# First mixture: gate and up products from scaled float16 pairs, prepared during linear attention

### What is the reference?

```python
x = _layernorm(x + _L0_attn_ref(x, ...))           # gated linear attention
x = _layernorm(x + _L0_ffn_ref(x, ...))            # the mixture changed here
x = _layernorm(x + _L1_attn_ref(x, ...))
x = _layernorm(x + _L1_ffn_ref(x, ...))

def _swiglu(h, w_gate_up, w_down):                  # w_gate_up: 1536 x 256, w_down: 256 x 768
    gate, up = split(h @ w_gate_up.T, 2)
    return silu(gate) * up @ w_down.T
# _L0_ffn_ref: normed = layernorm(x) * ln_gamma + ln_beta; top 2 of 8 by softmax(normed @ router_w.T)
for e in range(8):
    out = out + comb[:, e, None] * _swiglu(normed, gate_up_w[e], down_w[e])
out = out + _swiglu(normed, shared_gate_up_w, shared_down_w)
```

### What does the change do?

While the linear attention runs, the gate and up weights are loaded in 16 chunks of 128 x 1536, a scale for each chunk is computed from its sum of squares, and each chunk is written back to device memory as a float16 high and a float16 low part. The mixture loads these pairs (as many bytes as the float32 weights had). Each turned tile of x is scaled and split into two float16 parts, and each product of 512 columns is three one-pass products (high x high, high x low, low x high). The inverse scale is applied in the Silu and in the product of the gate. The down product stays in float32.

```diff
@@ gla: the DMA queue
+        weights(0)
         for t in range(9):
+            if t > 0:
+                pairs(2 * t - 1)
+                if t < 8:
+                    weights(2 * t)
             if t < 6:
                 ...
+            if t < 8:
+                pairs(2 * t)
+                weights(2 * t + 1)
@@ gla: ScalarE
+        def high(c):
+            e.wait_ge(S.g_ws, 16 * (c + 1))
+            if c > 0:
+                e.wait_ge(S.g_wst, 32 * c)
+            n = own.act.on(e.activation(WPH[:], WIN[:], ACT.Square, accum_out=K.WSS[:, c:c + 1]))
+            e.wait_ge(own.act.sem, n)
+            n = own.act.on(e.activation(K.WSC[:, c:c + 1], K.WSS[:, c:c + 1], ACT.Ln, bias=K.EPS[:, 3:4], scale=2.0 ** -30))
+            e.wait_ge(own.act.sem, n)
+            n = own.act.on(e.activation(K.WSC[:, c:c + 1], K.WSC[:, c:c + 1], ACT.Exp, scale=-0.5))
+            e.wait_ge(own.act.sem, n)
+            e.activation(WPH[:], WIN[:], ACT.Copy, scale=K.WSC[:, c:c + 1]).then_inc(S.wphi, 1)
                     e.activation(EM[:, h, :], PS[:, kb, :], ACT.Exp, scale=-1.0).then_inc(S.em, 1)
+                high(2 * t)
                 for p in HALF:
                     ...
             if t < 8:
+                high(2 * t + 1)
                 ...
                 for b in QUAD:
@@ gla: VectorE
+        def low(c):
+            e.wait_ge(S.wphi, c + 1)
+            if c > 0:
+                e.wait_ge(S.g_wst, 32 * c)
+            e.scalar_tensor_tensor(out=WPL[:], in0=WIN[:], scalar=K.WSC[:, c:c + 1], in1=WPH[:], op0=ALU.mult, op1=ALU.subtract).then_inc(S.wplo, 1)
                         a.then_inc(S.at, 1)
+            if t < 8:
+                low(2 * t)
             if t > 0:
                 e.wait_ge(S.rs1, u + 1)
                 ...
+                low(2 * t + 1)
                 for b in QUAD:
@@ moe: the DMA queue, last expert
             if t == 7:
                 e.wait_ge(S.m_st0, nth(6))
-                expert(7, 3584, 4608)
+                second(7, 3584, 4608)
                 e.wait_ge(S.pe_sdn, 16)
-                expert(7, 2048, 3584)
+                pairs(7, 4096, 6144)
+                second(7, 3072, 3584)
@@ moe: ScalarE
+        def high(s):
+            e.wait_ge(S.pe_xt, s + 1)
+            e.wait_ge(S.xsc, 2)
+            if s > 1:
+                e.wait_ge(S.pe_up, s - 1)
+            for k in HALF:
+                a = e.activation(XIH[s % 2][:, k, :], PS[:, 6 + s % 2, 128 * k:128 * k + 128], ACT.Copy, scale=XSC[:, k, s:s + 1])
+            a.then_inc(S.xih, 1)
+            if s + 1 < NT:
+                high(s + 1)
             if s < NT:
                 ...
-                e.activation(SI[:], gu[:, 0:768], ACT.Silu).then_inc(S.si, 1)
+                e.activation(SI[:], gu[:, 0:768], ACT.Silu, scale=UN[:, 0:1]).then_inc(S.si, 1)
@@ moe: VectorE
+        hidden(6)
+        scales()
+        added(6)
         ...
         def turned(s):
-            e.wait_ge(S.pe_xt, s + 1)
+            e.wait_ge(S.xih, s + 1)
             if s > 1:
                 e.wait_ge(S.pe_up, s - 1)
-            e.tensor_copy(XIT[s % 2][:], PS[:, 6 + s % 2, 0:256].rearrange("p (k s) -> p k s", k=2)).then_inc(S.xit, 1)
+            for k in HALF:
+                a = e.scalar_tensor_tensor(out=XIL[s % 2][:, k, :], in0=PS[:, 6 + s % 2, 128 * k:128 * k + 128], scalar=XSC[:, k, s:s + 1],
+                                           in1=XIH[s % 2][:, k, :], op0=ALU.mult, op1=ALU.subtract)
+            a.then_inc(S.xit, 1)
         for s in range(NT + 1):
+            if s + 1 < NT:
+                turned(s + 1)
             if s < NT:
                 ...
-                e.tensor_tensor(HI, gu[:, 768:1536], SI[:], ALU.mult).then_inc(S.hh, 1)
-            if s + 1 < NT:
-                turned(s + 1)
+                e.scalar_tensor_tensor(out=HI, in0=gu[:, 768:1536], scalar=UN[:, 0:1], in1=SI[:], op0=ALU.mult, op1=ALU.mult).then_inc(S.hh, 1)
@@ moe: TensorE
+        def up_rows(o, s, r, c):
+            e.wait_ge(S.xit, s + 1)
+            for k in HALF:
+                a = mm3(e, o, XIH[s % 2][:, k, :], XIL[s % 2][:, k, :], high(r, 1536 * k + 512 * c, 512), high(r, 3072 + 1536 * k + 512 * c, 512), k == 0, k == 1)
+            return a
                 r = e.value_load(TI[0:1, s:s + 1], min_val=0, max_val=7 * 4608)
-                e.wait_ge(S.xit, s + 1)
+                r16 = e.value_load(TI[0:1, 72 + s:73 + s], min_val=0, max_val=7 * 9216)
                 if s > 1:
                     e.wait_ge(S.ht, s - 1)
                 for c in HALF:
-                    for k in HALF:
-                        a = e.matmul(PS[:, b0 + c, :], XIT[s % 2][:, k, :], wide(r, 1536 * k + 512 * c, 512), start=k == 0, stop=k == 1)
+                    a = up_rows(PS[:, b0 + c, :], s, r16, c)
                 ...
-                for k in HALF:
-                    a = e.matmul(PS[:, b0 + 2, :], XIT[s % 2][:, k, :], wide(r, 1536 * k + 1024, 512), start=k == 0, stop=k == 1)
-                a.then_inc(S.pe_up, 1)
+                up_rows(PS[:, b0 + 2, :], s, r16, 2).then_inc(S.pe_up, 1)
```

More of the change, by code:

```diff
@@ L91 @@
     pe_x1 pe_qk pe_g2 pe_v pe_yt pe_tri pe_wo pe_at pe_kz pe_g pe_ob pe_sk pe_o pe_nt pe_lg
+    g_ws g_wst wphi wplo
     xhi xlo whi wlo xg ga gg vv yt ep em qg kd kg at kz sga sg ss sr yy xa mv1 rs1 mv2 rs2 n2 nr ntt lg""")
@@ L127, in gla @@
     SQ = sb("SQ", [128, 128])
+    WIN, WPH, WPL = sb("WIN", [128, 1536]), sb("WPH", [128, 1536], F16), sb("WPL", [128, 1536], F16)
     SS, SL, SR = sb("SS", [128, 16]), sb("SL", [128, 16]), sb("SR", [128, 16])
@@ L152, in sp, with weights, pairs @@
             e.dma_start(d[:], A[n]).then_inc(S.g_ld_out, 16)
+        def weights(c):
+            if c > 0:
+                e.wait_ge(S.wplo, c)
+            e.dma_start(WIN[:], A["we"][c // 2][:, 1536 * (c % 2):1536 * (c % 2) + 1536]).then_inc(S.g_ws, 16)
+        def pairs(c):
+            e.wait_ge(S.wplo, c + 1)
+            for d, o in ((WPH, 0), (WPL, 3072)):
+                e.dma_start(D.WP[c // 2][:, o + 1536 * (c % 2):o + 1536 * (c % 2) + 1536], d[:]).then_inc(S.g_wst, 16)
+        weights(0)
         for t in range(9):
+            if t > 0:
+                pairs(2 * t - 1)
+                if t < 8:
+                    weights(2 * t)
             if t < 6:
@@ L281, in act @@
             if t < 8:
+                high(2 * t + 1)
+                if t == 0:
+                    e.wait_ge(S.g_ld_out, 48)
+                    for i, d in enumerate((GAM, BET)):
+                        n = own.act.on(e.activation(GE[:, 256 * i:256 * i + 256], d[:], ACT.Square, accum_out=K.GBN[:, i:i + 1]))
+                    e.wait_ge(own.act.sem, n)
                 for b in QUAD:
@@ L293, in dve @@
     def dve(e):
-        ln_free = [0]
+        def low(c):
+            e.wait_ge(S.wphi, c + 1)
+            if c > 0:
+                e.wait_ge(S.g_wst, 32 * c)
+            e.scalar_tensor_tensor(out=WPL[:], in0=WIN[:], scalar=K.WSC[:, c:c + 1], in1=WPH[:], op0=ALU.mult, op1=ALU.subtract).then_inc(S.wplo, 1)
         for t in range(9):
@@ L584, in done @@
         e.wait_ge(S.g_nst, 128)
+        e.wait_ge(S.g_wst, 512)
     return namedtuple("Stage", "pe dve act pool sp done")(pe, dve, act, pool, sp, done)
@@ L648 @@
     pe_snt pe_sup pe_sdn pe_cnt pe_xt pe_up0 pe_up pe_ht pe_dn
-    snt ssu shs sxa lgs probs chosen gap gexp pos place te row hot wgt hots pe_idx half idx xit si hh ht yo""")
+    snt ssu shs sxa lgs probs chosen gap gexp pos place te row hot pe_ss qs qr un gsc xsc xih wgt hots pe_idx half idx xit si hh ht yo""")
 def moe(nc, A, K, PS, D, own, before):
@@ L663, in moe @@
     WALL = sb("WALL", [128, 8 * 4608])
-    SLT, ONE, CNT = sb("SLT", [128, 128]), sb("ONE", [128, 128]), sb("CNT", [128, 233])
+    SLT, ONE, CNT = sb("SLT", [128, 128]), sb("ONE", [128, 128]), sb("CNT", [128, 241])
     INC = sb("INC", [128, 32, 8])
     TL, IT, BT = (sb(n, [128, 8]) for n in ("TL", "IT", "BT_"))
-    TE, TI = sb("TE", [128, 72]), sb("TI", [128, 72], I32)
+    TE, TI = sb("TE", [128, 72]), sb("TI", [128, 144], I32)
+    TEF = sb("TEF", [128, 144])
     PF, TF, RF = sb("PF", [128, 2, 32]), sb("TF", [128, 2, 32]), sb("RF", [128, 2, 32])
@@ L671, in moe @@
     XI = [XB[:, i, :] for i in range(3)]
-    XIT = [sb(f"XIT{i}", [128, 2, 128]) for i in range(2)]
+    XIH, XIL = [[sb(f"XI{n}{i}", [128, 2, 128], F16) for i in range(2)] for n in "HL"]
+    QNS, UN, GSC = sb("QNS", [128, 3]), sb("UN", [128, 1]), sb("GSC", [128, 1])
+    XSC, POSR = sb("XSC", [128, 2, 72]), sb("POSR", [128, 256])
     SI, HB = sb("SI", [128, 768]), sb("HB", [128, 1536])
@@ L680, in moe @@
     CT = t8(SI[:, 0:576])
-    POS = t8(XIT[0][:].rearrange("p k s -> p (k s)"))
+    POS = t8(POSR[:])
+    ISC = POSR[:, 0:16]
+    W16 = WALL[:].bitcast(F16)
     at = lambda c, n, k: WALL[:, 7 * 4608 + c:7 * 4608 + c + n].rearrange("p (k n) -> p k n", k=k)
@@ L700, in sp, with pairs, second, expert @@
             e.dma_start(d, A[n]).then_inc(S.m_ld_shared, 16)
```

(81 more changed lines are left out.)

### What does the profiler show before the change?

One profiled execution on the slowest core, in us unless ns is written; L12 is line 12 of the kernel. 1 busy time (PEld: TensorE's weight loads), 2 busy tenths in 40 slices (PEclk: granted clock), 3 DMA queues, 4 the chain that ended last, 5 costly groups with the idle time before them and its releaser, 6 DMA issues.

```text
span 2802.0 us, 46707 instructions
## 1 busy us (share of the span) xinstructions
PE 2459.0 (88%) x16556; PEld 1489.0 (53%) x16556; DVE 1554.6 (55%) x2481; ACT 1246.9 (44%) x2339; POOL 636.4 (23%) x749
## 2 busy tenths in 40 slices
PE   7999996889999999965664899989998998998998
PEld 6888886556666666644552233333333333335787
DVE  3455444621122111128996877777777777732788
ACT  4544552211111111122111588868887887885100
POOL 2113112001111111126755122232232223221000
PEclk9999998899999999987876799999999999997999
DMA  2001100640001110133434010101011000001000
GB/s 88 31 31 49 36 23 27 251 166 31 31 31 33 31 32 31 31 109 110 145 104 141 23 45 25 36 21 45 25 35 38 28 27 23 35 2 61 8 23 31
DMA packets 79803, 146.58 MB, mean 52 GB/s; under 512 B 11760, under 2 KB 59120, under 8 KB 77920
## 3 DMA queue, kind: packets, MB, share of 16 engines
q1 hardware_dynamic: 73104, 125.89, 13.0%
q0 software_dynamic: 6480, 17.70, 2.1%
HBM read 95.45 MB, written 47.58 MB: 51 GB/s over the span
## 4 chain that ended last, share of the span: by engine, by line
PE 57%; DVE 10%; ACT 6%; issue 5%; DMA 1%; SPq 0%; POOL 0%; DVEq 0%; ACTq 0%; PEld 0%; POOLq 0%; PEldq 0%
PE PS L1852 9%; PE PS L1023 9%; PE PS L1041 7%; PE PS L1904 6%; PE PS L1876 5%; PE PS L1034 4%; ACT E L1672 4%; PE PS L1871 3%; PE PS L58 2%; PE PS L59 2%; PE PS L60 2%; DVE TT L1305 2%; DVE NM L1770 2%; PE PS L1028 2%; DVE PP L1268 1%
## 5 line engine op out<-in xcount | busy, mean ns | idle before, releaser
L1770 DVE TENSOR_REDUCE NM<-PS 128x2 f32<-128x1024 f32 (+3 forms) x608 | 692.1, 1163 | 236.2 <-PE PS L1876 227.2
L1672 ACT ACTIVATE E<-PS,SCL 128x512 f32<-128x512 f32 (+2 forms) x1280 | 734.3, 650 | 181.6 <-PE PS L1904 178.0
L1852 PE MATMUL PS<-E,VP 128*32 128x256 f32 (+1 forms) x5120 | 379.5, 379 | 0.6 <-ACT OT L1700 0.6
L1904 PE MATMUL PS<-QS,KS 50*128 50x512 f16 (+3 forms) x1536 | 301.5, 334 | 38.4 <-ACT E L1672 37.4
L929 DVE TENSOR_TENSOR HB<-PS,SI 128x768 f32<-128x768 f32 x71 | 68.0, 958 | 453.1 <-ACT SI L793 453.1
L1603 POOL TENSOR_SCALAR_AFFINE_SELECT E<-E 128x512 f32<-128x512 f32 x256 | 162.8, 636 | 492.9 <-ACT E L1672 492.9
L1023 PE MATMUL PS<-WALL,XIT 128*128 x568 | 258.5, 598 | 10.1 <-issue 8.0
L1876 PE MATMUL PS<-KS,QS 48*128 48x512 f16 (+3 forms) x1536 | 240.9, 346 | 10.1 <-DVE NM L1770 9.5
L787 ACT ACTIVATE HB<-PS 128x768 f32<-128x768 f32 x71 | 57.6, 811 | 428.3 <-PE PS L1028 428.3
L744 POOL DMA_INDIRECT XB<-x_normed,IDX x71 | 67.3, 948 | 630.4 <-PE PS L1007 523.6
L1852 PEld LDWEIGHTS PS<-E,VP 128*32 128x32 f32 x5120 | 109.8, 110 | 166.0 <-issue 125.5
(11 more groups left out here) (299 smaller groups left out, 3869.8 us busy)
## 6 DMA issues: line engine op xcount, KB each, us to landing
parts<-PP SPq DMA_DIRECT2D x32, 512.0 KB, 3.0
WALL<-in_we SPq DMA_DIRECT2D x7, 2304.0 KB, 9.5
ys_sorted<-YI SPq DMA_DIRECT2D x71, 128.0 KB, 1.7
QS<-parts SPq DMA_DIRECT2D x64, 128.0 KB
KS<-parts SPq DMA_DIRECT2D x64, 128.0 KB
values<-VS SPq DMA_DIRECT2D x8, 576.0 KB, 2.8
VP<-values SPq DMA_DIRECT2D x4, 1152.0 KB, 12.9
XTS<-in_xt SPq DMA_DIRECT2D x8, 512.0 KB, 3.5
```

Of the source, the lines that this page charges most:

```text
L1672: e.activation(dst, src, ACT.Exp, scale=K.SCL[:]).then_inc(S.ex, 1)
L1770: e.tensor_reduce(dst, src, AX, ALU.max).then_inc(S.mx, 1)
L1852: a = e.matmul(PS[32 * jj:32 * jj + 32, 7, 512 - n + c0:512 - n + c1], VP[b % 2][:, kt, 17 * hd:17 * hd + 32], E[:, m % NE, jj, c0:c1], st ...
L1904: a = e.matmul(PS[:, singles[i % 3], c:c + n], KS[w % 4][r, y, 128 * kt:128 * kt + 128], QS[w % 4][r, y, q0:q0 + n], start=True, stop=True)
```

### How long did it take before?

| | before |
|---|---|
| median of 3 runs | 2804.46 us (2801.71 to 2805.06) |
| profiled execution: its own time, span | 2803.7 us, 2802.0 us |
| mean granted TensorE clock | 0.937 |
| TensorE matmuls busy | 2459.0 us (88%) |
| VectorE busy | 1554.6 us (55%) |
| ScalarE busy | 1246.9 us (44%) |
| chain that ended last, by engine | PE 57%; DVE 10%; ACT 6%; issue 5% |

### What did the forecast say?

TensorE was taken to bound the 71 expert tiles. From 2804.5 us, 84 us saved there and 7 us added for preparation and scales gave 2727.5, predicted as 2728 us, range 2711 to 2758.

### Did it help?

The edit saved 3.2% of the run time.

The changed kernel takes 2713.77 us, the median of 4 runs (2709.31 to 2720.73), beside 2803.74 us of the kernel before: a ratio of 0.9682, interval 0.9659 to 0.9705, or 90 us less. The prediction was 2728 us, 2711 to 2758.

What follows compares the result with a forecast made beforehand.

Steps and rivals of the forecast that it cites:

- TensorE bounds the tiles: 71 expert tiles: TensorE is busy all through each tile's 8.61 us, so its time sets the tile.
- The pace of the one-pass products: Expert tiles: eighteen products at 0.227 us save 76 us, at 0.215 us 91 us; 84 us taken.
- ScalarE and VectorE stay far below: Expert tiles: both gain about half a microsecond a tile, stay far below 7.4 us and shouldn't become the bound.
- The preparation of the weights in linear attention: Linear attention: about 4.5 us ScalarE and 2.1 us VectorE a chunk, mostly in idle time; 3 us counted, mostly first step.
- the scales in the shared expert's part: Shared expert's part: computing the scales and the root was counted as 4 us of added time.
- The wait for the last expert's weights: Wait for the last expert's weights: stays as it is, since the bytes are the same.
- The way to the other side: Linear attention: preparation on the path in every step, 106 us, 5 more for scales: 2832 us; slower given 0.03.
- the milder one: Expert tiles: addresses taken from a register hold up issue of short products, shrinking the saving; no size or own chance given.

### Why was the prediction right, and which of its terms were off?

**The main cause.** The gain is the gate and up products of the 71 expert tiles, and within 0.3% nothing else. A tile's products take 18 x 0.2158 = 3.88 us where the float32 ones (six, each two records) took 12 x 0.429 = 5.15 us; the tile went from 8.61 to 7.35 us, 71 times, 90 us, and the kernel from 2803.7 to 2713.8 us. With the float32 products put back and all the rest of the change kept, the kernel took 2806.3 us beside 2809.3 us of the kernel before on that chip (ratio 0.9988, 0.9969 to 1.0008), and a tile 8.62 us. The Trainium skill ("FP8 and Floating Point Precision", TensorE Precision Notes) says that a true float32 product takes four passes through the array. The trace agrees: a float32 product takes 2 x 0.429 = 0.858 us from start to start and a one-pass product 0.2158, a fourth.

**TensorE bounds the tiles.** Right. It was busy through the whole tile before and is after (592.0 of 593.0 us and 500.6 of 501.6). With one of the three products left out the tile fell by 1.13 of the 1.29 us that TensorE saved.

**The pace of the one-pass products.** The prediction had two paces, 0.227 us from 4-byte operands in the second mixture and 0.215 us as half a float32 record, and took a saving between theirs, 84 us. This term was a little too small: float16 operands go at 0.2158 us, and it is 90 us. That the type of the operands is what differs was shown by giving the second mixture float16 operands: its products went from 0.2267 to 0.2156 us, and the part behind softmax attention from 258.3 to 249.8 us. The Trainium skill ("TensorE: Matmul & The Clock Gate", Wait — 56ns, not 53.3ns?) has 215.7 ns from start to start for back-to-back products of 512 columns at 2.4 GHz. The trace agrees for float16, at a granted clock of 1.00, and not for the 4-byte type.

**ScalarE and VectorE stay far below.** Right for the sum of their work: they gained 0.6 and 0.3 us a tile and are busy 2.2 and 2.0 us of its 7.35. But one chain through ScalarE is nearer than that sounds. The turned hidden rows have to be copied out before the down products' weights can be loaded, and this copy could end only 0.26 us later without holding them up. With one of the three products left out, 0.43 us less lay in front of that load, and 0.16 us a tile was lost.

**The preparation of the weights in linear attention, 3 us, and the scales in the shared expert's part, 4 us.** These terms were too large: neither cost can be seen. A chunk of weights takes ScalarE 3.8 us (1.50 + 0.22 + 0.29 + 0.20 + 1.58) and VectorE 1.81 us, in line with the estimates of 4.5 and 2.1, and linear attention with all sixteen of them ends at 493.7 us (before: 495.3). With the preparation alone, its results written and never read, the kernel took 2807.1 us beside 2809.3 (ratio 0.9992, 0.9975 to 1.0009). ScalarE still waits for TensorE behind both of the places in a step where a chunk was put, 6.0 and 8.3 us in the mean. The scales take VectorE 5.8 us in the shared expert's part, which went from 111.0 to 109.6 us all the same: TensorE had products in a row all that time. The run with float32 products back held both, the preparation and the scales, and took 2806.3 us beside 2809.3. The wait for the last expert's weights was forecast to stay, and TensorE's idle time ahead of the first tile's products went from 8.0 to 7.5 us.

**The sum.** The saving was 6 us too small and the costs 7 us too large. Both erred to the same side, so that the time came 14 us under the forecast, 3 us inside the low end of the range. The way to the other side, all the preparation on the path with 106 us, didn't happen, and neither did the milder one, that addresses from a register hold up the issue of short products: they start 0.2158 us apart.

### What carries over to other kernels?

Price a change of number format by starts, not by durations of records, and from a loop that already runs with the same operand type: 4-byte operands in a one-pass product gave 0.227 us per 512 columns and float16 ones 0.216, so three one-pass products save 21% of a float32 product in one case and 25% in the other. Work for another engine costs little where that engine is seen waiting for the bottleneck at the very place where it is put, for longer than the work takes: here 3.8 us of work went into waits of 9.5 and 12.2 us, and the time didn't change within 0.3%. Charging 7 us for safety was as large an error as that of the pace. After a loop's bottleneck is cut, look at the shortest slack of the chains beside it, counted to the weight load and not to the product: here 0.26 us, where leaving out one more product took 0.43 us out of that stretch.

### What did the runs show of the hardware?

In the second mixture a one-pass product of 512 columns with float16 operands starts every 0.2156 us and its stationary operand loads in 0.10 us; with the 4-byte type it is 0.2267 and 0.19 us, at a granted clock of 1.00 in both. The load runs beside the product ahead of it in both cases. Why the pace is 5% slower with 4 bytes, by the longer load or by the moving operand, is left open.

One kernel's runs differ by up to 20 us, and the granted clock goes with it: the kernel with the preparation alone took 2797.2 us at a mean clock of 0.940 and 2817.0 us at 0.931, the one with float32 products back 2796.1 us at 0.939 and 2814.4 us at 0.929, about 2 us for each 0.001. So a difference of 5 us between two single runs says nothing here. With ten runs beside 19 of the kernel before, the interval of the ratio was still 0.2% (5 us) to either side.
